# Attention kernel: normalising behind the diagonal of an odd bank, rows turned in the second PSUM bank, stores behind the read of the mixes

## The edit

The transposes of new rows write bank B of `psP`, and ScalarE takes them from there; TensorE no longer waits for that copy before the values. GpSimd's normalising of a unit stands behind the diagonal two banks after the one where its mixes were turned, and no longer one bank after. On SyncE's queue the store of a finished unit stands behind the read of the mixes, and no longer ahead of it.

```diff
@@ pe_turn
             for g in range(G4):
-                last = nc.tensor.transpose(psP[:, A, g * T:(g + 1) * T], xt[s][:, g, :, :].rearrange("p b e -> p (b e)"),
+                last = nc.tensor.transpose(psP[:, B, g * T:(g + 1) * T], xt[s][:, g, :, :].rearrange("p b e -> p (b e)"),
                                            ident[0:T, 0:T])
@@ act_take
-            nc.scalar.activation(x[ring][:].rearrange("p g s f -> p (g s f)"), psP[:, A, 0:XN], ACT.Copy) \
+            nc.scalar.activation(x[ring][:].rearrange("p g s f -> p (g s f)"), psP[:, B, 0:XN], ACT.Copy) \
               .then_inc(x_ready, 1)
@@ sync, in each unit
-                    if u >= LAG and is_out(u - LAG):
-                        sp.wait_ge(out_ready, outs(u - LAG))
-                        store_out(sp, step(u - LAG) * STEP + stream(u - LAG) * CHUNK + BEHIND, outs(u - LAG - 1) % 2)
                     if 0 <= u - 2 < added:
                         if u > 2:
                             sp.wait_ge(res_added, u - 2)
                         sp.wait_ge(o_out, O_OUT * (u - 1))
                         read_o(sp, u % 2)
+                    if u >= LAG and is_out(u - LAG):
+                        sp.wait_ge(out_ready, outs(u - LAG))
+                        store_out(sp, step(u - LAG) * STEP + stream(u - LAG) * CHUNK + BEHIND, outs(u - LAG - 1) % 2)
                     if u + 2 < units:
                         sp.wait_ge(q_out, Q_OUT * (u + 1))
                         read_q(sp, (u + 2) % Q_RING, u % 2)
@@ tensor, ahead of the values
                         if u + 2 < units:
                             pe.wait_ge(qr_copied, 2 * (u + 1))
-                        if u + 3 < units and first(u + 3):
-                            pe.wait_ge(x_ready, u + 1)
                         pe_values(pe, (u + 1) % X_RING, layer(u + 1))
@@ gpsimd, behind the diagonal of bank b
-                    u = at(b - 1, mixed_at)
+                    u = at(b - 2, mixed_at)
                     if u is not None and u < added:
                         pool.wait_ge(recip_done, u + 1)
```

## The program it belongs to

```python
def _interact(x, wq, wv, wr):
    b, f, e = x.shape
    d = e // H
    q = jnp.einsum('bfe,oe->bfo', x, wq).reshape(b, f, H, d)
    v = jnp.einsum('bfe,oe->bfo', x, wv).reshape(b, f, H, d)
    scores = jnp.einsum('bihd,bjhd->bhij', q, q) / d ** 0.5
    attn = softmax(scores, axis=-1)
    out = jnp.einsum('bhij,bjhd->bihd', attn, v).reshape(b, f, e)
    return relu(out + jnp.einsum('bfe,oe->bfo', x, wr))
# three layers of it, then
# y = sigmoid(linear(x) + mlp(x) + mlp(att))
```

## Where the time went without the edit

| | before |
|---|---|
| time, median of 3 runs | 4347.51 us (4347.05 to 4350.4) |
| time of the profiled execution | 4354.3 us |
| its span | 4352.5 us |
| TensorE (PE) busy | 4026.9 us, 93% |
| VectorE (DVE) busy | 2442.3 us, 56% |
| ScalarE (ACT) busy | 2388.0 us, 55% |
| GpSimd (POOL) busy | 2290.3 us, 53% |
| TensorE busy between 2000 and 3000 us | 963.70 us of 1000, granted clock 1.00 |
| TensorE busy between 3000 and 3600 us | 577.52 us of 600, granted clock 1.00 |

### Profiler output for the unedited kernel

The page is one execution under the profiler, slowest core; times in us unless marked ns, Lnnn a source line. Parts: engine busy times, 40 slices in busy tenths (PEclk is TensorE's granted clock), DMA queues, the critical chain, the costliest instruction groups (busy, mean ns, idle before and its releaser), DMA issues. The chain is left out here.

```text
span 4352.5 us, 137841 instructions
## 1 busy us (share of the span) xinstructions
PE 4026.9 (93%) x57871; PEld 3470.3 (80%) x57871; DVE 2442.3 (56%) x3353; ACT 2388.0 (55%) x4087; POOL 2290.3 (53%) x2143
## 2 busy tenths in 40 slices
PE   1999999799999999999999999999999996999998
PEld 1888888687877777777787777877777786989998
DVE  2555545366666666666666666666666663333332
ACT  0333333266666666676666666766666663333332
POOL 6777776066666666666666656666666660000000
PEclk7999999899999999999999999999999998999999
DMA  6222222156676666767667676676766655000000
GB/s 214 51 54 45 58 46 43 42 136 141 158 152 149 154 146 155 151 149 160 146 160 150 150 159 143 157 150 149 161 145 155 146 142 184 24 38 32 23 23 1
DMA packets 928549, 505.05 MB, mean 116 GB/s; under 512 B 703861, under 2 KB 876869, under 8 KB 921461
## 3 DMA queue, kind: packets, MB, share of 16 engines
q1 hardware_dynamic: 910980, 470.13, 45.4%
q0 software_dynamic: 13728, 14.08, 2.3%
q10 hardware_dynamic: 3296, 13.12, 0.8%
HBM read 301.54 MB, written 195.53 MB: 114 GB/s over the span
## 5 line engine op out<-in xcount | busy, mean ns | idle before, releaser
L1022 POOL TENSOR_TENSOR m_diag<-m,minus_diag 117x468 fp32r<-117x468 f32 x1440 | 1484.9, 1040 | 1036.9 <-DVE m L985 1014.1
L926 PE MATMUL psS<-q_heads,q_bd 128*117 128x156 f32 x8640 | 1444.8, 302 | 16.7 <-PEq L91 13.2
L926 PEld LDWEIGHTS psS<-q_heads,q_bd 128*117 128x117 f32 x8640 | 1246.1, 180 | 232.6 <-issue 182.7
L985 DVE TENSOR_REDUCE m<-psS 117x12 f32<-117x468 f32 x1440 | 894.1, 631 | 741.5 <-PE psS L926 726.1
L1041 ACT ACTIVATE e_sb<-psS 117x468 f32<-117x468 f32 x1438 | 778.8, 565 | 248.2 <-PE psS L934 232.0
L934 PE MATMUL psS<-m_diag,ones_block 117*117 117x468 f32 x1438 | 691.6, 481 | 65.8 <-POOL m_diag L1022 58.4
L723 ACT ACTIVATE v_sb<-psP,is_sample 117x512 f32<-117x512 f32 x810 | 497.7, 685 | 156.4 <-PE psP L704 153.7
L378 PE MATMUL dnn_ps<-dnn_xT,dnn_w_part 128*128 128x256 f32 (+1 forms) x3840 | 501.4, 292 | 52.9 <-PEq L91 52.9
L954 PEld LDWEIGHTS psO<-e_sb,v_sb 117*32 117x32 f32 x34432 | 406.3, 110 | 178.9 <-issue 174.6
L378 PEld LDWEIGHTS dnn_ps<-dnn_xT,dnn_w_part 128*128 128x128 f32 (+1 forms) x3840 | 484.0, 198 | 69.7 <-issue 53.7
L225 POOL DMA_INDIRECT dnn_x<-in_table,dnn_rows_now x325 | 451.5, 1389 | 153.8 <-issue 96.6
(11 more groups left out here) (68 smaller groups left out, 3236.3 us busy)
## 6 DMA issues: line engine op xcount, KB each, us to landing
q_heads<-q_rows SPq DMA_DIRECT2D x1080, 78.0 KB
o_rows<-o_back SPq DMA_DIRECT2D x267, 312.0 KB, 2.7
q_rows<-qr SPq DMA_DIRECT2D x540, 117.0 KB, 2.6
q_bd<-q_rows SPq DMA_DIRECT2D x810, 78.0 KB
o_dense<-o_rows SPq DMA_DIRECT2D x534, 117.0 KB
xt<-x_rows SPq DMA_DIRECT2D x180, 117.0 KB
att_rows<-x_out SPq DMA_DIRECT2D x174, 117.0 KB
x_rows<-dnn_x SPq DMA_DIRECT2D x16, 1248.0 KB, 4.6
```

What stands on the lines that cost most here:

```text
L926: last = nc.tensor.matmul(psS[0:T, b % RING, j * HC:(j + 1) * HC], q_bd[u % Q_RING][:, hf, g].rearrange("p s f -> p (s f)"), q_heads[u % Q ...
L985: nc.vector.tensor_reduce(m[:, b % RING, :], psS[0:T, b % RING, 0:HALF * HC].rearrange("p (h f) -> p h f", h=HEADS), AX_X, ALU.max).then_i ...
L1022: nc.gpsimd.tensor_tensor(m_diag[:, b % RING], m[:, b % RING, :].unsqueeze(2).to_broadcast([T, HEADS, F]), minus_diag[0:T, :].unsqueeze(1) ...
```

## A guess before measuring

TensorE was taken to set the time in the attention part, leaving only its idle time to win: 34.4 - 11 + 2 = 25 us, and 4347.5 - 25 = 4322 us, range 4302 to 4341.

## Timing with the edit

Change in run time: +1.1%.

The changed kernel takes 4399.12 us (median of 4 runs, 4393.12 to 4400.39) against 4348.57 us of the kernel before beside it (median of 4, 4347.05 to 4350.4). The ratio is 1.0113, with a 95% interval of 1.0096 to 1.0131: some 50 us slower. The profiled execution of the changed kernel is the fastest of its four, and that of the kernel before (4354.3 us) is slower than its four, so the two spans lie only 38.8 us apart.

A forecast was written before the change was run, and what follows sets the result against it.

The forecast's parts named there:

- reading the mixes ahead of a store brings the addition forward in a third of the units, worth a few microseconds: SyncE's queue: earlier residual addition, a few microseconds out of VectorE's 143.2 us waiting on that DMA; 2 us in the sum.
- TensorE sets the time throughout: Attention part, 1000 to 3600 us: TensorE busy about 96% of each stretch, so only its idle time can be won.
- The turning in bank B: TensorE's values start without waiting for the copy of turned rows out of PSUM: 34.4 us won at most.
- 11 us of it given back: A quicker TensorE meets the fixed-time round trip of the mixes later; put at 11 us lost.
- the round trip of the mixes: Mixes through memory: takes a fixed time; the addition already leaves only 0.19 us between a diagonal's end and the shift.
- The normalising: GpSimd, behind the next diagonal: brings one m_diag forward by 1.06 us, but neither gains nor costs much.
- the slack: Between GpSimd's normalising and VectorE's turning back: normalising would end some 0.4 us before, 2010.26 against 2010.69.
- The strongest way to a slower kernel: Slack gone, late turning back delays round trips and maxima: 76 us lost against 34 won, 4389 us; slower by over 0.2%: 0.08.

## Review

### Why the prediction was wrong

The forecast was 4322 us, 25 us faster; measured were some 50 us more.

**The main cause is the store behind the read of the mixes.** Moved alone, it makes the kernel slower by a factor of 1.0177 (1.0155 to 1.0199), 78 us on a chip where the kernel before takes 4396 us; with the store put back and the other two parts kept the kernel is at 0.9972 (0.9959 to 0.9985). The parts do not simply multiply: 1.0177, 0.9976 for the turning alone and 1.0010 for the normalising alone give 1.016, and the whole change measured 1.0113, on a chip where the kernel before takes 4349 us. SyncE's queue issues everything in one order. A pass of the queue runs from one write of the mixes to the next, and in a pass with a store it has little spare time: its issues fill 9.2 us of 10.98 us, and TensorE is idle for only 0.58 us of them. The read of the mixes must wait until their write has landed. The store used to be issued in that time. Behind the read it is not, the queue stands idle 1.76 us per pass instead of 0.17 us, and its load of q begins 6.15 us into the pass instead of 5.35 us. TensorE then waits 78.8 us for q where it waited 3.2 us. That the idle time alone can cost this much was shown by keeping the old order and only waiting for the landing ahead of the store: ratio 1.0183 (1.0166 to 1.0200). There TensorE waits for m_diag (116.6 us) and not for q (12.3 us), and how the lateness reaches m_diag is open.

**The step that failed** is "reading the mixes ahead of a store brings the addition forward in a third of the units, worth a few microseconds". The addition came forward, but hardly: in the mean over the passes with a store it begins 10.15 us after the mixes were turned back and not 10.48 us. The queue issues their write only 2.03 us after the turning back, where it was 0.77 us. VectorE's wait for the mixes did fall from 143.2 to 39.6 us, but its wait for the scores rose from 667.8 to 824.5 us. The price on the other side was put at nothing. The trace of the kernel before showed it: the queue waited 118.9 us for the landing of the mixes' write, and in the passes with a store hardly at all (0.17 us), because the store filled that time. It was taken that TensorE sets the time throughout; in six passes out of 18 the queue was nearly as full as TensorE, and with 1.76 us of idle time put into it, TensorE waits for it.

**The turning in bank B** was to win 34.4 us at most, with 11 us of it given back. Right in kind, too high in size. The waits are gone, and alone the part gains 10.5 us (ratio 0.9976, 0.9963 to 0.9988). The return was larger, and through another door than foretold. It was to come by the round trip of the mixes, which was said to take a fixed time; from their write to the addition it takes 9.71 us in passes with a store and 7.89 us in the others. What came was the queue: all of the waits for the copy lie in passes with a store (0.40 us per pass), where the queue is nearly full, and against the kernel with the normalising alone 42.0 us of waiting for the copy turned into 30.2 us of waiting for q.

**The normalising** was forecast to gain or cost little: alone it gives 1.0010 (1.0000 to 1.0020). Right. In the changed kernel GpSimd's normalising takes 1161 ns in the mean and not 1063 ns; TensorE's wait for m_diag is shorter all the same. In the working of the slack, 2015.40 + half of 1.90 is 2016.35 and not 2016.37, which changes nothing.

**The strongest way to a slower kernel** was given as the turning back coming late, with 4389 us. That the measured time came near it is luck, for the reason was wrong: SyncE's queue waits for the turned-back mixes 159.2 us in the changed kernel and 206.0 us before, and with the normalising moved alone the kernel stays at 1.0010, so they are not what comes late.

**The sum by the traces** of the changed kernel and the one before: waits of TensorE for q 78.8 - 3.2 = +75.6 us, for the copy -34.4 us, for m_diag 45.4 - 56.7 = -11.3 us, together +29.9 us. To this comes the clock, an estimate: TensorE spent 34.1 us at half its clock between 1000 and 3600 us and not 13.7 us, and loses half of the 20.4 us between them, +10 us. That makes 40 us against 4391.3 - 4352.5 = 38.8 us between the spans. TensorE's busy time agrees with the estimate for the clock: it is 4038.3 - 4026.9 = 11.4 us longer. The medians lie 50.6 us apart; the rest is in the two executions that were profiled, the fastest of four after the change and one slower than the four before it.

### What to carry to other kernels

An engine that is busy 96% of the time in the mean need not be the one that sets the pace in every stage: lay out the issuing queue pass by pass, by kind of pass, and add up what it issues and where it idles. In a queue with one order, a transfer that waits for nothing belongs between an issue and the wait for its landing; moving it behind that wait leaves the queue idle for the landing. Of that idle time a part is lost once the queue is nearly full: here 1.76 - 0.17 = 1.59 us more per pass with a store, against some 50 us in 84 such passes, 0.6 us each. A wait removed in a stage where something else sets the pace comes back as another wait, so its total in the list of waits is a bound and not a gain.

### What the runs showed of the hardware

TensorE's clock fell after some waits of a few microseconds. In the changed kernel TensorE waits for q in the middle of a bank, and goes on with its clock at one half (timeline; then the busy time by stretch, with the granted clock as the third number from the end of the row):

```profile
2178.92 0.87 PE L926 MATMUL psS<-q_heads,q_bd 128*117 128x156 f32 x2 [2.67 <-DMA q_heads<-q_rows]
2179.40 0.79 PE L934 MATMUL psS<-m_diag,ones_block 117*117 117x468 f32 x1
2179.98 1.76 PE L926 MATMUL psS<-q_heads,q_bd 128*117 128x156 f32 x6
```

```profile
2175.00:2179.00 4.00, 1.33 (x12) 1.09 (x10) 0.65 (x1) 2.40 (x5) 0.73 (x1) 0.95 0.80 235
2179.00:2182.00 3.00, 3.00 (x10) 2.52 (x10) 1.39 (x3) 0.56 (x1) 0.97 (x1) 0.50 0.31 87
2182.00:2190.00 8.00, 7.71 (x165) 6.08 (x164) 4.93 (x7) 5.00 (x10) 4.58 (x5) 1.00 0.74 155
```

The shift takes 0.79 us and not 0.48 us, six score matmuls 1.76 us and not 0.97 us. The granted clock is 0.50 there, the lower of the two levels (1.2 GHz), 0.95 over the stretch with the wait, and 1.00 after. Not every such wait was followed by a lower clock: of the 13 in the changed kernel that took 1.8 us or more, 8 were. The clock records of the traces give 13.7 us at this level between 1000 and 3600 us before the change and 34.1 us after. On another chip they give 44.4 us with the normalising moved alone, which ran as fast as the kernel before within 0.2%, and 71.7 us with the store moved alone; on a third chip 109.2 us with the old order and the wait for the landing ahead of the store, and 136.5 us with the store behind both reads. So a part of the waiting is paid for twice.

Issuing is no small item. The fourteen transfers of a pass with a store keep SyncE's queue busy for some 9 us of 11, with 2.01 us for four loads of q and 1.33 us for the two halves of a store. The Trainium skill, page "DMA: Bandwidth & Descriptors", section "Issuing engines are not separate DMA queues", calls the time that a sequencer takes to initiate a DMA usually small relative to the DMA itself. For a single transfer the traces agree: the mixes' write is issued in 0.55 us and lands 2.7 us after its issue began, in the median before the change. Added up over a pass it is not small.

A transfer landed later with a store straight ahead of it in the same queue. With the store moved behind both reads, to the end of the pass, the read that waits for the mixes' write begins 6.14 us after that write in the mean with a store straight ahead, and 3.22 us otherwise, in one and the same run. By the section "Queues, rings and completion order" of the same page of the Trainium skill, each DMA engine takes its descriptors in the order of the ring; the 6.14 us agree with that, though no run here separates the order in the ring from the load on the engines.
